# A routed feed-forward on half visits: 64 slots of each of two experts on two column tiles, with gathered second weights

## The chip, the core and the metric

The kernel runs on one core of a Trainium2 chip, in float32 throughout. The metric is the device time of one execution in microseconds.

## What is computed

Input x is 4 batches of 256 tokens with 256 channels. A first part (a two-way decaying sum over tokens, a gate and a linear scan) gives x1 = x + attention; a second two-way sum gives the rows on which a router and a feed-forward work. The change is in the feed-forward:

```python
logits = x2 @ w_router.T              # 1024 tokens, 8 experts
scores = sigmoid(logits)
topk_w, topk_i = top_k(scores, 2);  topk_w /= sum(topk_w)
expert_out = (silu(x2 @ wg[e].T) * (x2 @ wu[e].T)) @ wd[e].T       # inner width 640
out = x1 + sum over the 2 chosen e of topk_w * expert_out
         + sum over 2 shared experts of the same, unweighted
```

## The kernel before, in words

Each engine has a program of its own (`block.sync`, `block.gpsimd`, `block.scalar`, `block.vector`, `block.tensor`), in an order written out by hand, and they meet on semaphores. Weights of the 8 routed and 2 shared experts are loaded once into `WE` (15 KB per partition and expert), four of them early, four late in space that the first part has used. The first part goes batch by batch; the shared experts of batch m are computed while batch m+1 is in the first part (L1018 gate and up, L1029 down; `shared_act`, L761 and L767, on VectorE).

After the last batch VectorE works out the routing (L844 to L918): for each token its two experts, and for each choice a slot, such that every expert's slots start at a multiple of 128. It writes the slot indices (`SLI`, L909), then for each tile of 128 slots its expert (`EJI`, L918). Then it does the last batch's shared activations, and GpSimd scatters 16 times 128 rows (a row is 256 channels, the first choice, two weights and the token number) to `slots` in DRAM (L423). TensorE in that time does the shared experts of the last batch.

The routed stage makes 23 visits (`NTILES` = 16 + 7), each one tile of 128 slots of one expert, in a software pipeline over two buffers p. For visit t:

- SP loads 128 slot rows from `slots` (L347, L355) when TensorE and VectorE are done with the buffer; `slot_x` on TensorE transposes them (L1103, for the first two L1085), ScalarE copies them to `XST` (L607, L621).
- `gate_up` on TensorE (L1114): 6 matmuls, 128 stationary columns of slots, 1280 columns of weights streaming, two halves of the contraction, into three PSUM banks.
- ScalarE: silu of the gate (L613). VectorE: the product with up (L940).
- `act_t`: TensorE transposes the product in 5 pieces (L1123), ScalarE copies the result to `GAT` (L617).
- `down` on TensorE (L1130): 5 matmuls of 256 columns. VectorE multiplies by each slot's weight (`weighted`, L947) and sets the token index (L948), and GpSimd adds the rows into `out` in DRAM by an indirect accumulating DMA (L432), one at a time: it waits for the landing of the one before.

TensorE's order is slot_x(t+1), act_t(t-1), gate_up(t), down(t-1), in a loop of two visits a turn after the first three. Slots without a token carry weights of 0 and a token number past the end. SP's last instructions are the loads of slots; GpSimd's are the accumulates.

## Time and profile before

| | us |
|---|---|
| runs, median (lowest, highest) of 3 | 361.18 (361.09, 364.83) |
| the profiled execution, its time | 361.75 |
| the profiled execution, its span | 360.0 |
| mean granted TensorE clock in it, share of full | 0.976 |

The span runs from the first instruction to the last in the profiled execution. PE is TensorE's matmuls, PEld its weight loads, DVE VectorE, ACT ScalarE, POOL GpSimd, SP SyncE; a q behind an engine is its sequencer or its DMA queue. `L1114` is a line of the kernel. q0 is the queue of GpSimd's DMAs, q1 that of SP's.

### The profile page before, as it was taken

The numbers are of one execution on the slowest core, as the hardware profiler recorded it, in microseconds if no ns is written. First come the engines' busy times: TensorE is split into PE (matmuls) and PEld (weight loads), VectorE is DVE, ScalarE is ACT, GpSimd is POOL, SyncE is SP. The second block draws the span as 40 slices with busy tenths as digits, with TensorE's granted clock in tenths as the row PEclk, the third lists the DMA queues.
The fourth block names the chain that finished last, engine by engine and source line by source line (L and its number), as shares of the span: only waits on it lengthen the run. The fifth ranks groups of instructions, "written<-read, shape, count | busy, mean of one in ns | idle before, by whom it ended". The sixth has DMA issues, their size and how long they took to land.

```text
span 360.0 us, 4708 instructions
## 1 busy us (share of the span) xinstructions
PE 311.9 (87%) x1337; PEld 235.5 (65%) x1338; DVE 187.7 (52%) x428; ACT 127.3 (35%) x234; POOL 69.7 (19%) x82
## 2 busy tenths in 40 slices
PE   0363959998998898899989999999999999999980
PEld 0242848876877687788846676667766776677660
DVE  5989889888999899684011123212222222122220
ACT  6043735865676567112041212221222222222210
POOL 5815000000000000057401111311131113111221
PEclk9996998999999999999999999999999999999996
DMA  8999930000000002995311311231123112321121
GB/s 257 441 338 366 426 163 0 0 31 0 0 0 29 0 1 92 391 375 212 103 46 30 46 29 29 42 46 30 29 42 45 30 29 34 50 33 29 29 24 20
DMA packets 15356, 35.28 MB, mean 98 GB/s; under 512 B 1649, under 2 KB 13041, under 8 KB 14065
## 3 DMA queue, kind: packets, MB, share of 16 engines
q1 hardware_dynamic: 11120, 29.86, 23.2%
q0 software_dynamic: 4080, 5.15, 9.4%
q10 hardware_dynamic: 144, 0.14, 0.3%
q8 instruction: 5, 0.08, 0.1%
q14 instruction: 7, 0.05, 0.0%
HBM read 25.62 MB, written 9.52 MB: 98 GB/s over the span
## 4 chain that ended last, share of the span: by engine, by line
PE 49%; DVE 24%; issue 8%; POOL 8%; ACT 6%; DMA 3%; DVEq 0%; ACTq 0%; SPq 0%; POOLq 0%
PE ps L1114 28%; PE ps L1130 13%; POOL slots L423 4%; DVE sb_weights L685 4%; DVE sb_weights L688 4%; PE ps L1123 3%; PE ps L1018 2%; DVE sb_weights L697 2%; DVE sb_gate_times_tanh L761 1%; PE ps L1103 1%; DVE sb_weights L718 1%; DVE sb_weights L702 1%; ACT L491 1%; ACT sb_z_first L493 1%; ACT sb_z_first L491 1%
## 5 line engine op out<-in xcount | busy, mean ns | idle before, releaser
L1114 PE MATMUL ps<-sb_weights,sb_slot_x_t 128*128 x276 | 102.8, 522 | 0.8 <-ACT sb_slot_x_t L621 0.7
L1114 PEld LDWEIGHTS ps<-sb_weights,sb_slot_x_t 128*128 128x128 f32 x276 | 50.7, 190 | 46.3 <-issue 45.2
L1018 PE MATMUL ps<-sb_x_t,sb_weights 128*128 128x256 f32 x320 | 73.0, 387 | 7.5 <-DVE sb_shared_act L767 7.5
L1018 PEld LDWEIGHTS ps<-sb_x_t,sb_weights 128*128 128x128 f32 x320 | 61.4, 194 | 17.3 <-DVE sb_shared_act L767 9.1
L940 DVE TENSOR_TENSOR sb_weights<-sb_weights,ps 128x640 f32<-128x640 f32 x23 | 18.9, 821 | 91.9 <-PE ps L1114 91.9
L432 POOL DMA_INDIRECT out<-sb_weights,sb_slot_token_idx x23 | 35.8, 1555 | 142.0 <-DVE sb_slot_token_idx L948 139.1
L1130 PE MATMUL ps<-sb_weights 128*128 x230 | 53.5, 380 | 0.9 <-ACT sb_weights L617 0.9
L1130 PEld LDWEIGHTS ps<-sb_weights 128*128 128x128 f32 x230 | 43.7, 190 | 6.9 <-issue 1.1
L1029 PE MATMUL ps<-sb_weights,sb_shared_act 128*128 128x256 f32 x160 | 37.0, 384 | 4.2 <-DVE sb_shared_act L767 4.2
L423 POOL DMA_INDIRECT slots<-sb_x_rows,sb_slot_idx x16 | 15.6, 977 | 128.6 <-DVE sb_slot_idx L909 124.0
L617 ACT COPY sb_weights<-ps 128x640 f32<-128x640 f32 x23 | 15.9, 692 | 69.5 <-PE ps L1123 69.5
L1029 PEld LDWEIGHTS ps<-sb_weights,sb_shared_act 128*128 128x128 f32 x160 | 29.9, 190 | 10.3 <-DVE sb_shared_act L767 6.6
L613 ACT ACTIVATE sb_weights<-ps 128x640 f32<-128x640 f32 x23 | 16.2, 703 | 56.9 <-PE ps L1114 56.9
L1037 PE MATMUL ps<-sb_weights,sb_ident 128*128 128x256 f32 x28 | 9.8, 523 | 23.2 <-DVE sb_weights L708 15.1
L947 DVE TENSOR_SCALAR sb_weights<-ps,sb_slot_weight 128x256 f32<-128x256 f32 x23 | 11.1, 484 | 34.5 <-PE ps L1130 34.5
L543 ACT ACTIVATE sb_tanh_gate<-ps 128x256 f32<-128x256 f32 x40 | 14.4, 377 | 34.3 <-PE ps L1018 17.7
L1037 PEld LDWEIGHTS ps<-sb_weights,sb_ident 128*128 128x128 f32 x28 | 7.5, 277 | 24.7 <-issue 14.8
L761 DVE SCALAR_TENSOR_TENSOR sb_gate_times_tanh<-sb_tanh_gate,ps 128x256 f32<-128x256 f32 x40 | 16.5, 413 | 4.9 <-ACT sb_tanh_gate L543 4.9
L688 DVE TENSOR_TENSOR_SCAN sb_weights<-sb_weights 128x515 f32<-128x515 f32 x16 | 18.8, 1216 | 0.4
L685 DVE TENSOR_TENSOR_SCAN sb_weights<-sb_weights 128x515 f32<-128x515 f32 x16 | 18.7, 1209 | 0.0
L767 DVE TENSOR_TENSOR sb_shared_act<-sb_gate_times_tanh,ps 128x256 f32<-128x256 f32 x40 | 16.8, 419 | 1.1
L1123 PE MATMUL ps<-sb_ident,sb_weights 128*128 128x128 f32 x115 | 16.4, 273 | 0.8 <-DVE sb_weights L940 0.8
(149 smaller groups left out, 292.7 us busy)
## 6 DMA issues: line engine op xcount, KB each, us to landing
sb_weights<-wall SPq DMA_DIRECT2D x10, 1920.0 KB, 14.0
slots<-sb_zero_row SPq DMA_DIRECT2D x1, 3120.0 KB, 26.1
sb_slot_rows<-slots SPq DMA_DIRECT2D x24, 130.0 KB, 2.1
out<-sb_base_rows SPq DMA_DIRECT2D x4, 256.0 KB, 2.1
sb_weights<-fT SPq DMA_DIRECT2D x1, 768.0 KB, 5.9
...
out<-sb_weights,sb_slot_token_idx POOLq DMA_INDIRECT x23, 3.8
...
```

Of the source, the lines that this page charges most:

```text
L423: g.indirect_dma_start(slots, bass.IndirectOffsetOnAxis(SLI[:, j:j + 1], axis=0), XR[:, tt, :], None).then_inc(s_rows_done, 16)
L432: g.indirect_dma_start(out, bass.IndirectOffsetOnAxis(TI[:, p:p + 1], axis=0), YB[:, p, :], None, compute_op=ALU.add).then_inc(s_acc, 16)
L685: last = v.tensor_tensor_scan(SBK[:, k, ::-1], D[L][:, ::-1], EK[:, k, ::-1], 0.0, ALU.mult, ALU.add)
L688: last = v.tensor_tensor_scan(SF[:, k, :], D[L], EK[:, k, :], 0.0, ALU.mult, ALU.add)
L761: v.scalar_tensor_tensor(TGG[:, c % 2, :], TG[:, c % 2, :], 1.0, PS[:, c % 4, 0:T], ALU.add, ALU.mult).then_inc(s_tgg_done, 1)
L940: v.tensor_tensor(GA, SG, psGU[p][:, I:2 * I], ALU.mult).then_inc(s_ga_done, 1)
L1018: last = mm(PS[:, c % 4, g * T:(g + 1) * T], WE[:, E + j, a0:a0 + P], X2T[:, hc, :], start=(hc == 0), stop=(hc == CC - 1))
L1029: last = mm(psB[:, tt * C:(tt + 1) * C], ACTS[:, j, ic, tt * P:(tt + 1) * P], WE[:, E + j, a0:a0 + C], start=False, stop=(j + tt + ic == N ...
L1037: mm(PS[:, 0, 0:T], IDENT[:, :], XA[:, 0, 0:T], start=True, stop=True)
L1114: last = mm(psGU[p][:, b0:b0 + n], XST[:, p, hc, :], wflat[:, bass.ds(e * WCOLS + (hc * GU + b0), n)], start=(hc == 0), stop=(hc == CC - 1))
L1123: last = nc.tensor.transpose(psA[:, ic * P:(ic + 1) * P], GA[:, ic * P:(ic + 1) * P], IDENT[:, :])
L1130: last = mm(psGU[p][:, GU:GU + C], GAT[:, ic * P:(ic + 1) * P], wflat[:, bass.ds(e * WCOLS + (DOWN + ic * C), C)], start=(ic == 0), stop=( ...
```

## The change

The experts' slots now start at multiples of 64. There are at most 39 halves of 64 slots, and a visit takes two in a row, 2t and 2t+1, which may belong to two experts: `NTILES` is 20. In each matmul of `gate_up` and `down` the first 64 slots are stationary in the left half of the array (PSUM partitions 0 to 63), with the first half's expert out of the resident `WE`; the last 64 in the right half, with weights of the second half's expert, which GpSimd gathers from DRAM for every visit, by row index `GI` = 128 x expert + partition: 128 rows of 10,240 B into `WBG[t % 2]` and 128 of 5,120 B into `WBD[t % 2]`. These buffers lie where the first part's weights, `Z1`, shared activations and shared expert weights were.

- GpSimd: the gathers of visit 0 (gate and up) between the scatters of the first and of the second choice; those of visit 1 and of both downs behind the scatters; then in visit t the gate and up of t+2 once gate_up(t) is done, the down of t+1 once down(t-1) is done, and then the accumulate of t-1.
- The turn of the activation leaves TensorE and ScalarE: VectorE does it with 16 transposes of 32 partitions by 160 elements (5 blocks of 32 x 32 each), 8 before `weighted(t-1)` and 8 after. `GAT` has two buffers. TensorE's order is slot_x(t+1), gate_up(t), down(t-1).
- As a visit may hold one token twice, first choices are accumulated into `out` and second choices into a second half of it (`TM`, `TK`; the second half is zeroed at the start along with the padding rows), and after the last visit one GpSimd DMA adds the second half to the first, 1 MB from DRAM to DRAM.
- The routing counts in halves (compare arrays of 128 and 320 elements in place of 64 and 192), and has a few short operations more, all behind the slot index.
- All loops over visits are straight code.

```diff
 DOWN = CC * GU
-NTILES = 2 * TT + E - 1
-NPAD = NTILES + 1
+HALF = P // 2
+NHALF = 2 * NTOK // HALF + E - 1
+NTILES = (NHALF + 1) // 2
+NHP = 2 * NTILES
+HPE = NTOK // HALF
 SEG = T + 1
+QUAD = 32
 W1 = CC * SEG + 1
 BEFORE_PROJECT = 6
...
+    WZ = sb("w_in_and_z_first", [P, DOWN])
+    WIN = WZ[:, 0:2 * CC * C].rearrange("p (g c n) -> p g c n", g=2, c=CC)
+    Z1 = WZ[:, 2 * CC * C:2 * CC * C + CC * T].rearrange("p (c t) -> p c t", c=CC)
+    WBG = [WZ[:, :], WE[:, E, 0:DOWN]]
...
+    WBD = [ACTS[:, 0, :, :].rearrange("p i t -> p (i t)"), WE[:, E, DOWN:WCOLS]]
...
+    GAT = [carve(dead, used2, I) for _ in range(2)]
...
+        sp.dma_start(out[NTOK:2 * NTOK + P, :].rearrange("(j p) c -> p j c", p=P),
+                     ZROW[:, 0:C].unsqueeze(1).to_broadcast([P, TT + 1, C])).then_inc(s_out_stored, 16)
...
-        with sp.Fori(1, NPAD // 2) as h:
-            for p in range(2):
-                t = sp.snap(2 * h + p)
-                sp.wait_ge(s_xt_done, t - 1)
-                sp.wait_ge(s_w_done, t - 1)
-                sp.dma_start(XS[:, p:p + 1, :], tiles[:, bass.ds(t, 1), :]).then_inc(xs[p], 16)
+        for t in range(2, NTILES):
+            sp.wait_ge(s_xt_done, t - 1)
+            sp.wait_ge(s_w_done, t - 1)
+            sp.dma_start(XS[:, t % 2, :], tiles[:, t, :]).then_inc(xs[t % 2], 16)
...
-        g.iota(ZROW[:, ROW - 1:ROW], [[0, 1]], base=NTOK, channel_multiplier=1, **exact).then_inc(s_zrow, 2)
-        g.iota(XR[:, :, ROW - 1], [[P, TT]], base=0, channel_multiplier=1, **exact).then_inc(s_tokc, 1)
+        g.iota(ZROW[:, ROW - 1:ROW], [[0, 1]], base=2 * NTOK, channel_multiplier=1, **exact).then_inc(s_zrow, 1)
+        g.memset(ZROW[:, C:C + 1], -1.0).then_inc(s_zrow, 1)
+        g.iota(XR[:, :, ROW - 1], [[P, TT]], base=NTOK, channel_multiplier=1, **exact).then_inc(s_tokc, 1)
...
-        for k in range(2):
-            for tt in range(TT):
-                j = k * TT + tt
-                g.indirect_dma_start(slots, bass.IndirectOffsetOnAxis(SLI[:, j:j + 1], axis=0),
-                                     XR[:, tt, :], None).then_inc(s_rows_done, 16)
-
-        def accumulate(t, p, first=False):
+
+        def scatter_rows(k, tt):
+            j = k * TT + tt
+            g.indirect_dma_start(slots, bass.IndirectOffsetOnAxis(SLI[:, j:j + 1], axis=0),
+                                 XR[:, tt, :], None).then_inc(s_rows_done, 16)
+
+        def second_gate_up(t):
+            g.indirect_dma_start(WBG[t % 2], None, wall_gu,
+                                 bass.IndirectOffsetOnAxis(GI[:, t:t + 1], axis=0)).then_inc((s_bg_a, s_bg_b)[t % 2], 16)
+
+        def second_down(t):
+            g.indirect_dma_start(WBD[t % 2], None, wall_dn,
+                                 bass.IndirectOffsetOnAxis(GI[:, t:t + 1], axis=0)).then_inc((s_bd_a, s_bd_b)[t % 2], 16)
+
+        def accumulate(t):
             pool.wait_ge(s_y_done, t + 1)
-            if not first:
+            if t:
                 pool.wait_ge(s_acc, 16 * t)
-            pool.sem_inc(s_turn, 1)
             pool.wait_ge(s_out_stored, 16 * (B + 1))
-            g.indirect_dma_start(out, bass.IndirectOffsetOnAxis(TI[:, p:p + 1], axis=0), YB[:, p, :],
+            g.indirect_dma_start(out, bass.IndirectOffsetOnAxis(TI[:, t % 2:t % 2 + 1], axis=0), YB[:, t % 2, :],
                                  None, compute_op=ALU.add).then_inc(s_acc, 16)
 
-        accumulate(0, 0, first=True)
-        with pool.Fori(0, NTILES // 2) as h:
-            for k in range(2):
-                accumulate(2 * h + (1 + k), (1 + k) % 2)
+        for tt in range(TT):
+            scatter_rows(0, tt)
+        pool.wait_ge(s_gi, 1)
+        pool.wait_ge(s_gate_i, B)
+        pool.wait_ge(s_rc1, B)
+        second_gate_up(0)
+        for tt in range(TT):
+            scatter_rows(1, tt)
+        pool.wait_ge(s_gu_done, (B - 1) * NSH * IC + IC)
+        second_gate_up(1)
+        pool.wait_ge(s_down_done, B)
+        second_down(0)
+        second_down(1)
+        for t in range(NTILES):
+            if t + 2 < NTILES:
+                pool.wait_ge(s_up_done, t + 1)
+                second_gate_up(t + 2)
+            if t:
+                if t + 1 < NTILES:
+                    pool.wait_ge(s_dn_done, t)
+                    second_down(t + 1)
+                accumulate(t - 1)
+        accumulate(NTILES - 1)
         pool.wait_ge(s_acc, 16 * NTILES)
+        pool.dma_start(out[0:NTOK, :], out[NTOK:2 * NTOK, :], accum_op=ALU.add,
+                       max_dma_last_dim=4096).then_inc(s_comb, 16)
+        pool.wait_ge(s_comb, 16)
...
         def slot_x(t, p):
             act.wait_ge(s_xt_done, t + 1)
-            act.wait_ge(s_at_done, t - 1)
             act.wait_ge(s_up_done, t - 1)
             a.copy(XST[:, p, :, :].rearrange("p c n -> p (c n)"), psX).then_inc(s_xst_done, 1)
 
-        def silu(t, p, first):
+        def silu(t, p):
             act.wait_ge(s_gate_done, t + 1)
-            if not first:
+            if t:
                 act.wait_ge(s_ga_done, t)
             a.activation(SG, psGU[p][:, 0:I], ACT.Silu).then_inc(s_sg_done, 1)
-
-        def act_t(t):
-            act.wait_ge(s_at_done, t + 1)
-            a.copy(GAT, psA).then_inc(s_att_done, 1)
 
         for t, ps in ((0, psI), (1, psR)):
             act.wait_ge(s_xt_done, t + 1)
             a.copy(XST[:, t, :, :].rearrange("p c n -> p (c n)"), ps[:, 0:C]).then_inc(s_xst_done, 1)
         base_rows(B - 1, B)
-        silu(0, 0, True)
-        with act.Fori(0, NTILES // 2) as h:
-            for k in range(2):
-                t = act.snap(2 * h + (1 + k))
-                p = (1 + k) % 2
-                act_t(t - 1)
-                slot_x(t + 1, 1 - p)
-                silu(t, p, False)
-        act_t(NTILES - 1)
+        silu(0, 0)
+        for t in range(1, NTILES):
+            if t + 1 < NTILES:
+                slot_x(t + 1, (t + 1) % 2)
+            silu(t, t % 2)
...
+        halves = EJF[:, :].rearrange("p (t h) -> p h t", h=2)
+        v.tensor_scalar(GIF[:, :], halves[:, 1, :], float(P), PIO[:, 0:1], ALU.mult, ALU.add).then_inc(s_r_gi, 1)
+        dve.wait_ge(s_r_gi, 1)
+        v.tensor_copy(GI[:, :], GIF[:, :]).then_inc(s_gi, 1)
         v.tensor_copy(EJI[:, :], EJF[:, :]).then_inc(s_ej_done, 1)
+        for h in range(2):
+            last = v.tensor_copy(EJV[h * HALF:(h + 1) * HALF, :], halves[h * HALF:(h + 1) * HALF, h, :])
+        last.then_inc(s_ejv, 1)
...
-        def weights(t, p, loads):
-
-            dve.wait_ge(xs[p], loads)
-            c1 = (slice(t, t + 1) if isinstance(t, int) else bass.ds(t, 1))
-            v.tensor_scalar(WM[:, c1], XS[:, p, C:C + 1], EJF[:, c1], XS[:, p, C + 2:C + 3], ALU.is_equal,
+        def weights(t, p):
+            dve.wait_ge(xs[p], 16 * (t // 2 + 1))
+            v.tensor_scalar(WM[:, t:t + 1], XS[:, p, C:C + 1], EJV[:, t:t + 1], XS[:, p, C + 2:C + 3], ALU.is_equal,
                             ALU.mult).then_inc(s_w0_done, 1)
-            v.tensor_copy(TK[:, c1], XS[:, p, C + 3:C + 4])
+            v.tensor_scalar(TM[:, t:t + 1], XS[:, p, C:C + 1], EJV[:, t:t + 1], -float(NTOK), ALU.is_equal,
+                            ALU.mult).then_inc(s_t0_done, 1)
+            dve.wait_ge(s_t0_done, t + 1)
+            v.tensor_tensor(TK[:, t:t + 1], TM[:, t:t + 1], XS[:, p, C + 3:C + 4], ALU.add).then_inc(s_tk_done, 1)
             dve.wait_ge(s_w0_done, t + 1)
-            v.tensor_tensor(WT[:, c1], WM[:, c1], XS[:, p, C + 1:C + 2], ALU.add).then_inc(s_w_done, 1)
-
-        def gate_up(t, p, first):
+            v.tensor_tensor(WT[:, t:t + 1], WM[:, t:t + 1], XS[:, p, C + 1:C + 2], ALU.add).then_inc(s_w_done, 1)
+
+        def gate_up(t, p):
             dve.wait_ge(s_sg_done, t + 1)
             dve.wait_ge(s_up_done, t + 1)
-            if not first:
-                dve.wait_ge(s_at_done, t)
+            if t:
+                dve.wait_ge(s_att_done, t)
             v.tensor_tensor(GA, SG, psGU[p][:, I:2 * I], ALU.mult).then_inc(s_ga_done, 1)
 
-        def weighted(t, p, wait_acc):
+        def act_t(t, p, slot_quads):
+            dve.wait_ge(s_ga_done, t + 1)
+            if t >= 2:
+                dve.wait_ge(s_dn_done, t - 1)
+            for q in slot_quads:
+                for r in range(P // QUAD):
+                    src = GA[q * QUAD:(q + 1) * QUAD, :].rearrange("p (i r j) -> p i r j", r=P // QUAD, j=QUAD)
+                    dst = GAT[p][r * QUAD:(r + 1) * QUAD, :].rearrange("p (i q j) -> p i q j", q=P // QUAD, j=QUAD)
+                    last = v.transpose(dst[:, :, q, :], src[:, :, r, :])
+            if q == P // QUAD - 1:
+                last.then_inc(s_att_done, 1)
+
+        def weighted(t, p):
             dve.wait_ge(s_dn_done, t + 1)
-            if wait_acc:
+            if t >= 2:
                 dve.wait_ge(s_acc, 16 * (t - 1))
-            c1 = (slice(t, t + 1) if isinstance(t, int) else bass.ds(t, 1))
-            v.tensor_scalar(YB[:, p, :], psGU[p][:, GU:GU + C], WT[:, c1], None, ALU.mult)
-            v.tensor_copy(TI[:, p:p + 1], TK[:, c1]).then_inc(s_y_done, 1)
-
-        weights(0, 0, 16)
-        gate_up(0, 0, True)
-
-        for t in (1, 2):
-            weights(t, t % 2, 16 * (t // 2 + 1))
-            gate_up(t, t % 2, False)
-            weighted(t - 1, (t - 1) % 2, False)
-        with dve.Fori(1, NTILES // 2) as h:
-            for k in range(2):
-                t = dve.snap(2 * h + (1 + k))
-                p = (1 + k) % 2
-
-                weights(t, p, (h + (1 + k)) * 16)
-                gate_up(t, p, False)
-                weighted(t - 1, 1 - p, True)
-        weighted(NTILES - 1, (NTILES - 1) % 2, True)
+            v.tensor_scalar(YB[:, p, :], psGU[p][:, GU:GU + C], WT[:, t:t + 1], None, ALU.mult)
+            dve.wait_ge(s_tk_done, t + 1)
+            v.tensor_copy(TI[:, p:p + 1], TK[:, t:t + 1]).then_inc(s_y_done, 1)
+
+        dve.wait_ge(s_ejv, 1)
+        for t in range(NTILES):
+            weights(t, t % 2)
+            gate_up(t, t % 2)
+            act_t(t, t % 2, range(0, 2))
+            if t:
+                weighted(t - 1, (t - 1) % 2)
+            act_t(t, t % 2, range(2, 4))
+        weighted(NTILES - 1, (NTILES - 1) % 2)
...
+        bg, bd = (s_bg_a, s_bg_b), (s_bd_a, s_bd_b)
+
+        def first_expert(t):
+            return pe.value_load(EJI[0:1, 2 * t:2 * t + 1], min_val=0, max_val=E - 1)
+
+        def slot_x(t, p):
+            pe.wait_ge(xs[p], 16 * (t // 2 + 1))
             pe.wait_ge(s_xst_done, t)
             for cc in range(CC):
                 last = nc.tensor.transpose(psX[:, cc * P:(cc + 1) * P], XS[:, p, cc * P:(cc + 1) * P], IDENT[:, :])
             last.then_inc(s_xt_done, 1)
 
-        def gate_up(t, p, wait_y):
-            e = expert(t)
+        def gate_up(t, p):
+            e = first_expert(t)
             pe.wait_ge(s_xst_done, t + 1)
+            pe.wait_ge(bg[p], 16 * (t // 2 + 1))
             for b0 in range(0, GU, 512):
-                if b0 == 1024 and wait_y:
+                if b0 == 1024 and t >= 2:
                     pe.wait_ge(s_y_done, t - 1)
                 n = min(512, GU - b0)
                 for hc in range(CC):
-                    last = mm(psGU[p][:, b0:b0 + n], XST[:, p, hc, :], wflat[:, bass.ds(e * WCOLS + (hc * GU + b0), n)],
+                    a0 = hc * GU + b0
+                    mm(psGU[p][0:HALF, b0:b0 + n], XST[:, p, hc, 0:HALF], wflat[:, bass.ds(e * WCOLS + a0, n)],
+                       start=(hc == 0), stop=(hc == CC - 1))
+                    last = mm(psGU[p][HALF:P, b0:b0 + n], XST[:, p, hc, HALF:P], WBG[p][:, a0:a0 + n],
                               start=(hc == 0), stop=(hc == CC - 1))
                 if b0 == 512:
                     last.then_inc(s_gate_done, 1)
             last.then_inc(s_up_done, 1)
 
-        def act_t(t):
-            pe.wait_ge(s_ga_done, t + 1)
+        def down(t, p):
+            e = first_expert(t)
+            pe.wait_ge(s_att_done, t + 1)
+            pe.wait_ge(bd[p], 16 * (t // 2 + 1))
             for ic in range(IC):
-                last = nc.tensor.transpose(psA[:, ic * P:(ic + 1) * P], GA[:, ic * P:(ic + 1) * P], IDENT[:, :])
-            last.then_inc(s_at_done, 1)
-
-        def down(t, p):
-            e = expert(t)
-            pe.wait_ge(s_att_done, t + 1)
-            for ic in range(IC):
-                last = mm(psGU[p][:, GU:GU + C], GAT[:, ic * P:(ic + 1) * P],
-                          wflat[:, bass.ds(e * WCOLS + (DOWN + ic * C), C)], start=(ic == 0), stop=(ic == IC - 1))
+                a0 = ic * C
+                mm(psGU[p][0:HALF, GU:GU + C], GAT[p][:, ic * P:ic * P + HALF],
+                   wflat[:, bass.ds(e * WCOLS + (DOWN + a0), C)], start=(ic == 0), stop=(ic == IC - 1))
+                last = mm(psGU[p][HALF:P, GU:GU + C], GAT[p][:, ic * P + HALF:(ic + 1) * P],
+                          WBD[p][:, a0:a0 + C], start=(ic == 0), stop=(ic == IC - 1))
             last.then_inc(s_dn_done, 1)
 
         pe.wait_ge(s_act_done, B * NSH * IC)
-        gate_up(0, 0, False)
+        gate_up(0, 0)
         pe.wait_ge(s_base, B)
         pe.wait_ge(s_xst_done, 2)
-        for t in (1, 2):
-            slot_x(t + 1, (t + 1) % 2, 16 * ((t + 1) // 2 + 1))
-            act_t(t - 1)
-            gate_up(t, t % 2, t == 2)
+        for t in range(1, NTILES):
+            if t + 1 < NTILES:
+                slot_x(t + 1, (t + 1) % 2)
+            gate_up(t, t % 2)
             down(t - 1, (t - 1) % 2)
-        with pe.Fori(1, NTILES // 2) as h:
-            for k in range(2):
-                t = pe.snap(2 * h + (1 + k))
-                p = (1 + k) % 2
-
-                slot_x(t + 1, 1 - p, (h + 2) * 16)
-                act_t(t - 1)
-                gate_up(t, p, True)
-                down(t - 1, 1 - p)
-        act_t(NTILES - 1)
         down(NTILES - 1, (NTILES - 1) % 2)
```

`wall_gu` and `wall_dn` hold the routed experts' weights once more, as one row for each expert and partition.

## Rows read from the trace of the kernel before

**Rows 1.** Page of the profile: the span, and the busy tenths in 40 slices

```profile
span 360.0 us, 4708 instructions
...
PE   0363959998998898899989999999999999999980
...
DVE  5989889888999899684011123212222222122220
...
DMA  8999930000000002995311311231123112321121
```

**Rows 2.** Chain that ended last, in order of time: start us, us, what

```profile
174.06 0.96 POOL slots L423
175.32 2.53 DMA slots<-sb_x_rows,sb_slot_idx
178.24 2.29 DMA sb_slot_rows<-slots
181.75 4.57 PE ps L1114 x12
...
202.77 4.30 PE ps L1114 x12
207.07 2.16 PE ps L1130 x10
209.44 0.55 PE ps L1123 x5
209.99 4.30 PE ps L1114 x12
...
344.28 2.17 PE ps L1130 x10
```

**Rows 3.** Windows, 255 to 344.28 us: length, busy of each engine, clock, DMA share, GB/s

```profile
255.00:344.28 89.28, 89.28 (x358) 60.43 (x357) 21.76 (x72) 20.74 (x37) 19.38 (x13) 1.00 0.25 37
```

**Rows 4.** Timeline around the start of the routed stage: start us, us, engine, line

```profile
168.66 8.80 PE L1029 MATMUL ps<-sb_weights,sb_shared_act 128*128 128x256 f32 x40
...
177.87 0.80 SPq L347 DMA_DIRECT2D sb_slot_rows<-slots  x2
```

**Rows 5.** Groups by line from 255 to 360 us: xcount | busy us, mean ns | idle

```profile
L1114 PEld LDWEIGHTS ps<-sb_weights,sb_slot_x_t 128*128 128x128 f32 x151 | 27.8, 190 | 24.8 <-issue 24.1
...
L432 POOL DMA_INDIRECT out<-sb_weights,sb_slot_token_idx x15 | 23.3, 1550 | 82.4 <-DVE sb_slot_token_idx L948 79.4 <-DMA out<-sb_weights,sb_slot_token_idx 3.0
L940 DVE TENSOR_TENSOR sb_weights<-sb_weights,ps 128x640 f32<-128x640 f32 x13 | 10.7, 821 | 49.9 <-PE ps L1114 49.9
```

**Rows 6.** Timeline of VectorE in the routing, 150.9 to 151.7 us

```profile
150.99 0.36 DVE L860 TENSOR_TENSOR sb_onehot<-sb_iota_e,sb_top_idx 128x64 f32<-128x64 f32 x2
151.39 0.22 DVE L864 TENSOR_TENSOR sb_chosen<-sb_onehot 128x64 f32<-128x64 f32 x1
```

**Rows 7.** Timeline of the last visits, 339.9 us to the end

```profile
339.93 0.27 DVE L929 TENSOR_SCALAR sb_slot_weight_tmp<-sb_slot_rows,sb_tile_expert 128x1 f32 x1
...
340.31 0.16 DVE L933 TENSOR_TENSOR sb_slot_weight<-sb_slot_weight_tmp,sb_slot_rows 128x1 f32 x1
...
346.57 0.48 DVE L947 TENSOR_SCALAR sb_weights<-ps,sb_slot_weight 128x256 f32<-128x256 f32 x1 [1.38 <-PE ps L1130]
346.97 0.14 DVE L948 CAST sb_slot_token_idx<-sb_slot_token 128x1 uint32 x1
...
348.01 1.55 POOL L432 DMA_INDIRECT out<-sb_weights,sb_slot_token_idx  x1 [5.57 <-DVE sb_slot_token_idx L948]
...
352.54 1.55 POOL L432 DMA_INDIRECT out<-sb_weights,sb_slot_token_idx  x1 [2.98 <-DMA out<-sb_weights,sb_slot_token_idx]
```

**Rows 8.** DMA queues, 30 to 50 us: packets, MB, share of 16 engines

```profile
q1 hardware_dynamic: 612, 7.79, 92.7%
```

**Rows 9.** DMA queues, 255 to 340 us

```profile
q0 software_dynamic: 1728, 1.57, 17.0%
q1 hardware_dynamic: 1727, 1.60, 7.3%
```

More of the change, by code:

```diff
@@ L49, with build @@
 EXP_LIM = float(np.exp(np.float32(LIM)))
-def build(nc, ctx, xT, fT_d, params, winT, wgateT, wrT, wall, slots, out):
+def build(nc, ctx, xT, fT_d, params, winT, wgateT, wrT, wall, wall_gu, wall_dn, slots, out):
     def sem(name):
@@ L181, in build @@
     s_tokc = sem("tokc")
-    s_turn = sem("turn")
+    s_gi = sem("second_rows")
+    s_t0_done = sem("is_first")
+    s_tk_done = sem("slot_target")
+    s_comb = sem("choices_added")
+    s_r_gi = sem("r_gi")
+    s_ejv = sem("slot_experts")
+    s_bg_a = sem("second_gate_up_a")
+    s_bg_b = sem("second_gate_up_b")
+    s_bd_a = sem("second_down_a")
+    s_bd_b = sem("second_down_b")
     def sb(name, shape, dt=F32):
@@ L208, in build @@
     XST = sb("slot_x_t", [P, 2, CC, P])
-    WT = sb("slot_weight", [P, NPAD])
-    WM = sb("slot_weight_tmp", [P, NPAD])
-    TK = sb("slot_token", [P, NPAD])
+    WT = sb("slot_weight", [P, NTILES])
+    WM = sb("slot_weight_tmp", [P, NTILES])
+    TK = sb("slot_token", [P, NTILES])
+    TM = sb("slot_token_tmp", [P, NTILES])
     TI = sb("slot_token_idx", [P, 2], U32)
@@ L229, in build @@
     SLI = sb("slot_idx", [P, 2 * TT], U32)
-    EJF = sb("tile_expert", [P, NPAD])
-    EJI = sb("tile_expert_i", [P, NPAD], I32)
+    EJF = sb("half_expert", [P, NHP])
+    EJI = sb("half_expert_i", [P, NHP], I32)
+    EJV = sb("slot_expert", [P, NTILES])
+    GIF = sb("second_rows_f", [P, NTILES])
+    GI = sb("second_rows", [P, NTILES], U32)
+    PIO = sb("iota_p", [P, 1])
     WS = sb("weight_sum", [P, TT])
     IOE = sb("iota_e", [P, TT, E])
-    IO128 = sb("iota_128", [P, E, E])
-    IOJ = sb("iota_tiles", [P, NPAD, E])
+    IO64 = sb("iota_64", [P, E, HPE])
+    IOJ = sb("iota_halves", [P, NHP, E])
     MASK = sb("scan_mask", [P, E, TT])
@@ L857, in _ @@
         dve.wait_ge(s_r_ixf, 1)
-        dve.wait_ge(s_tri1, 4)
+        dve.wait_ge(s_tri1, 5)
         for k in range(2):
@@ L896, in _ @@
         dve.wait_ge(s_r_ct, 2)
-        v.tensor_scalar(ST[:, :], ST[:, :], float(P), -1.0, ALU.mult, ALU.add).then_inc(s_r_ct, 1)
+        v.tensor_scalar(ST[:, :], ST[:, :], float(HALF), -1.0, ALU.mult, ALU.add).then_inc(s_r_ct, 1)
         dve.wait_ge(s_r_ct, 3)
@@ L1093, in _ @@
         wflat = WE[:, :, :].rearrange("p e n -> p (e n)")
-        def expert(t):
-            c1 = (slice(t, t + 1) if isinstance(t, int) else bass.ds(t, 1))
-            return pe.value_load(EJI[0:1, c1], min_val=0, max_val=E - 1)
-        def slot_x(t, p, loads):
-            pe.wait_ge(xs[p], loads)
+        bg, bd = (s_bg_a, s_bg_b), (s_bd_a, s_bd_b)
[3 more added lines that the diff above has]
+            pe.wait_ge(xs[p], 16 * (t // 2 + 1))
             pe.wait_ge(s_xst_done, t)
@@ L1176, in weights @@
         return np.concatenate([gu, dn], axis=2)
+    routed = weights(L0_ffn_wg, L0_ffn_wu, L0_ffn_wd)
     arrays = {
@@ L1188 @@
         "wrT": arr(arr(L0_ffn_w_router).T),
-        "wall": arr(np.concatenate([weights(L0_ffn_wg, L0_ffn_wu, L0_ffn_wd),
-                                    weights(L0_ffn_sg, L0_ffn_su, L0_ffn_sd)], axis=0)),
+        "wall": arr(np.concatenate([routed, weights(L0_ffn_sg, L0_ffn_su, L0_ffn_sd)], axis=0)),
+        "wall_gu": arr(routed[:, :, 0:DOWN].reshape(E * P, DOWN)),
+        "wall_dn": arr(routed[:, :, DOWN:WCOLS].reshape(E * P, IC * C)),
     }
@@ L1194 @@
             for k, a in arrays.items()}
-    slots = nc.dram_tensor("slots", [NPAD * P, ROW], F32, kind="Internal").ap()
-    out = nc.dram_tensor("out", [NTOK + P, C], F32, kind="ExternalOutput").ap()
+    slots = nc.dram_tensor("slots", [NTILES * P, ROW], F32, kind="Internal").ap()
+    out = nc.dram_tensor("out", [2 * NTOK + P, C], F32, kind="ExternalOutput").ap()
     with ExitStack() as ctx:
         build(nc, ctx, args["xT"], args["fT"], args["params"], args["winT"], args["wgateT"],
-              args["wrT"], args["wall"], slots, out)
+              args["wrT"], args["wall"], args["wall_gu"], args["wall_dn"], slots, out)
     r = run_bass_kernel_spmd(nc, [arrays], core_ids=[0])
```

26 lines of the change are left out of this document (11 added, 15 removed).

## The prediction

> **What bounds the kernel now.** I read the slices of the page first [rows 1]: up to slice 5 the DMA engines are full, then the work goes through the engines, and from slice 20 on only TensorE is full (9 in every slice), VectorE and ScalarE stand at 1 to 2 tenths, DMA at 1 to 5. The chain of waits [rows 2] says the same of the routed stage: from 181.75 to 346.45 us it is TensorE nearly without a break. The stretch 255 to 344.28 us has TensorE busy for 89.28 of 89.28 us at a granted clock of 1.00, its full level of 2.4 GHz [rows 3]. One visit (128 slots) is a period: gate and up 4.30, down 2.16, turning the activation 0.55, and the turn of the next rows, which ends at 209.44 where down ended at 209.23, 0.21; the next visit's gate and up starts at 209.99, 7.22 us after the last [rows 2]. There are 23 visits. Ahead of the stage the chain is GpSimd's 16 row scatters, issued 1.26 us apart (174.06 to 175.32), their landing at 177.85, the load of the first slots at 177.87 and the landing at 180.53 [rows 2, 4]; the shared expert's matmuls end at 177.46, just ahead of it [rows 4].
>
> **The visits.** NTILES goes from 23 to 20 (39 halves of 64, in pairs), whatever the routing. In a visit each matmul is split in two: 64 stationary columns of one expert on PSUM partitions 0 to 63, 64 of the other on 64 to 127, each streaming as many columns as the whole did. So the count of matmuls doubles, and all hangs on whether the pair runs side by side. No row of before shows a column tile. Lower end: side by side, so 4.30 + 2.16 as now, with turning of the next rows 0.21: 6.67. Upper end: one after the other, 8.60 + 4.32 + 0.21 = 13.13. In the program each matmul is two records (12 records for 6 matmuls in rows 2), so the order is A1 A2 B1 B2; A2 can run beside B1, and B2 beside the next A1, but the first and last of a group stand alone. That is one 256-column record (2.16 / 10 = 0.22) for gate and up, and one for down: 0.43. Going from whole-width transposes to tiles and back may expose two loads of about 0.1. I take half of 0 to 0.65: 0.33, so a TensorE visit of 7.0 us. The loops become straight code; a loop's turn costs nothing to be won in 7.22, and fetching longer code is taken as hidden. I take this end because nothing in the data path argues against it, and the weight loads (190 ns each) already lie wholly under matmuls [rows 3, 5]: TensorE as a supply isn't short of issue.
>
> The Trainium skill, in "TensorE: Matmul & The Clock Gate" (Part 3, packing small matmuls), tells of three column tiles measured at 2.38 times one; an estimate by the same efficiency of 79% would make the pair 6.46 / 0.79 = 8.2 and a visit 8.4 us. The same part says that "LDWEIGHTS overlaps with in-flight MATMULs only when row_grp differs"; both tiles here use all rows. The trace disagrees for whole-width loads: they overlap matmuls of the same rows with TensorE never idle [rows 3, 5]. What it would do to tiles is the second rival. "TensorEngine Tiling (Array Packing)" (key properties) says a change of tiling mode drains the engine; my 0.33 is of that kind, but comes from rows.
>
> **VectorE.** The five TensorE transposes (0.55) and ScalarE's eviction behind them go, and 16 VectorE transposes of 32 x 160 take their place. None is in the trace. Per element: 128x640 takes 821 ns [rows 5] and a 128x64 op pair 0.36 for two, 0.22 for a single one less its overlap [rows 6], so some (821 - 220) / 576 = 1.04 ns per element, and 0.14 per 64-element op in a row. For 160: 0.14 + 96 x 1.04 ns = 0.24 in a row, or 0.22 + 0.10 = 0.32 if each one's fixed part shows; double the element rate would give 0.41. I take 0.25, next to the lower end since the 16 don't wait on each other: 4.0 us. A visit of VectorE: slot weights now 339.93 to 340.47 = 0.54 for three operations [rows 7], with one more and one more wait 0.8; the product 0.82 + 0.05 [rows 5]; 4.0; the weighted rows 346.57 to 347.11 = 0.54 plus a wait, 0.6 [rows 7]. Sum 6.3, under 7.0. Latency: down(t) now comes after gate and up(t+1), so from the end of gate and up(t) there are 7.0 us for 0.87 + 2.0 + 0.6 (weighted(t-1), whose down has ended by 2.4) + 2.0 = 5.5. Cover 1.5 us; it is gone at 0.29 per transpose, where VectorE's own sum passes 7.0 too.
>
> **DMA.** Each visit gathers the second half's weights: 128 rows of 10,240 B and of 5,120 B, 1.97 MB. Weight loads alone move 7.79 MB in 92.7% of 20 us [rows 8], 420 GB/s: 4.7 us. The accumulate and the slot rows remain: 17.0% and 7.3% of 85 us over 12 visits, 1.2 and 0.5 us each [rows 9]. Sum 6.4 of 7.0 us: it fits, as long as gathers of GpSimd's queue run like these loads; below 1.97 / (7.0 - 1.7) = 370 GB/s the DMA is the bound. Bounds: 420 GB/s, and the 110 GB/s of the same queue's 1 KB accumulates (131 KB in 1.2 us). I take the former, by packet size. The gate/up gather has from the end of gate and up(t) to the start of gate and up(t+2), 9.4 us, for issue 1, landing about 2, transfer 3.1 and what is ahead of it. GpSimd issues three per visit: 0.96 + 0.96 + 1.55 [rows 2, 5], 3.5 of 7.0, in line: behind its wait for a landed accumulate (3.8 us now, some 6 behind a gather) stand the next gathers; it still ends 1 us before the next is due.
>
> **Start.** One gather is issued between the two groups of scatters: 1.27 us on the chain. A second gather (1.31 MB) and two of 0.66 MB are issued right behind the last scatter and share the DMA engines with the load of the first slots: between 0 and 3 us; I take 1.5. The routed stage starts at 181.75 + 1.27 + 1.5 = 184.5. Its semaphores (second-expert rows, gates and reciprocals of the last batch) are up by then: the slot index is done before 156 us, and the rows' two short operations follow it. The longer routing arrays (320 for 192 elements) and three more short operations lie after the slot index; they hold the shared expert's VectorE work back by some 0.7 us, covered by the scatters, which end 0.4 + 1.3 us later than its matmuls [rows 2, 4]; the zero fill of out grows by 1.05 MB, 2.5 us of a DMA stretch that nothing needs until 155 us.
>
> **End.** Gate and up(0) 4.8, gate and up(1) 4.7 with no down between, 0.3 waiting for the first turned activation, then 18 periods of 7.0: last gate and up ends at 184.5 + 9.8 + 126 = 320.3. Now it ends at 344.28 [rows 2]. From there: turned at 5.5, down to 8.1, weighted 8.7, issue 9.6 (0.9 from 347.11 to 348.01), landed 13.3 (3.74), 0.8 to the next issue [rows 2, 7]. New there: out[second half] is added to out, 1.05 MB from DRAM to DRAM. At the accumulate's 110 GB/s that is 9.6 + 2.6 = 12.2 us, at 420 GB/s 2.5 + 2.6 = 5.1; larger pieces should help, the read and rewrite shouldn't: I take 10. Then 3.7 to the end as now (352.54 + 3.75 = 356.3 to 360.0). Sum 13.3 + 0.8 + 10 + 3.7 = 27.8, against 15.7 now.
>
> **Sum.** 320.3 + 27.8 = 348.1 us of span; against 360.0 this is 3 visits of 7.22 (-21.7), 18 periods 0.22 shorter (-4.0), the first spacing shorter (-1.3), the start +2.8, the end +12.1, rounding aside. The profiled execution took 361.75, 1.75 over its span, and 0.57 over the median of the runs, so 349.3 to 349.9 as a median. I say 350.
>
> **Rivals.**
> (a) Slower: the two tiles take turns, all of it in TensorE's matmuls of the routed stage. Then 184.5 + 9.0 + 8.8 + 18 x 13.13 + 30.4 + 1.75 = 471 us. For: nothing in the trace shows two matmuls at once; against: nothing that forbids it. It decides from 7.6 us per visit (12 us of gain over 19 periods), less than a tenth of the way to 13.13. Chance 0.17.
> (b) Slower: they overlap, but each record waits for its own half-width load, half of 190 ns [rows 5], on 22 to 44 records: 2.1 to 4.2 us a visit, 9.1 to 11.2, so 388 to 426 us. Whole-width loads show no such gap. The skill's rule on row groups, above, points here. Chance 0.11.
> (c) VectorE binds: at 0.32 per transpose 7.4 us a visit and 357 us, at 0.41 8.9 and 384. For: 32-partition operations have as much fixed cost as full ones. Chance 0.14.
> (d) The gathers bind: at 300 GB/s 6.6 + 1.7 = 8.3 us a visit, 373 us. For: DMA would be at 6.4 of 7.0 already, and GpSimd waits in line. Chance 0.10. The skill's "SBUF — State Buffer" (the trap of VectorE blocking DMA) has GpSimd's descriptor writing shut out during some VectorE modes; if transposes were one of them, an estimate for this case would be 6.3 + 3.5 = 9.8 us a visit. The trace's overlap of the two is too small to judge.
> That the change would not cut visits isn't a rival: 20 is written into the program.
>
> **Numbers.** My forecast has 0.48, with an own range of 337 (no drain 6.67, add at 5, start +1.3) to 358. Range 335 to 415: (a) and the top of (b) stay out, 0.20. A measurement here tells 1% from no change, so faster is under 357.6: 0.44 of the forecast and 0.06 of (c) and (d), 0.50; same 0.10; slower 0.40.
>
> **What would show it.** Right: 20 groups of 24 + 20 matmul records, starts 7.0 apart; VectorE transposes at 0.25 and VectorE near 90% in the stage; DMA slices at 9 with about 300 GB/s; gate and up never waiting for a gather; a tail of 28 us. Wrong: matmul groups of 8.6 us; TensorE idle before down with VectorE transposes as releaser; TensorE idle before gate and up with a gather as releaser; a final add far from 10 us.

## The result, and the profile after

| | before | after |
|---|---|---|
| median of 4 runs, us | 361.47 | 406.34 (398.11 to 414.46) |
| ratio of the comparison, 95% interval | | 1.106 [1.090, 1.121] |
| profiled execution, span, us | 360.0 | 408.0 |

The change is slower by 11%, where 350 us was forecast. The four runs of the new kernel took 398.11, 402.80, 409.88 and 414.46 us; the ratio rests on the two lower ones (400.5 in the mean, 39 us over the kernel before), and the profiled execution is that of 409.88. Its trace thus shows some 9 us more than the ratio does.

The page after, the lines that answer to [rows 1], with TensorE's granted clock in tenths of its full 2.4 GHz:

```profile
span 408.0 us, 5118 instructions
...
PE   0437979889899989975859595969889884959400
...
DVE  5898899989889978400767676767899893767600
...
PEclk9995999999999999996989898989999996989865
DMA  8999800000000199755466767575798884563142
```

TensorE was full in the routed stage; now it goes 5, 9, 5, 9, and VectorE is near full only from about 285 to 335 us. No engine is the bound over the whole stage: something makes them wait for each other. The chain of waits names it (start us, us, what; here from 223 to 250 us, which answers to the period in [rows 2]):

```profile
223.63 5.54 DMA sb_slot_rows<-slots
229.17 0.04 issue
229.21 0.45 PE ps L1158 x2
229.68 0.38 ACT sb_slot_x_t L656
230.07 1.01 PE ps L1171
231.10 0.83 PE ps L1171
...
234.99 0.42 PE ps L1171
235.46 0.71 ACT sb_weights L662
...
236.38 0.83 DVE sb_weights L989
...
243.94 0.16 DVE sb_slot_weight L982
244.16 6.20 DMA sb_slot_rows<-slots
```

One round takes 20.5 us (223.63 to 244.16) and holds two visits. SP may load the slot rows of visit t+2 only when VectorE has taken visit t's weights out of the buffer (L982), and that instruction stands behind the 16 transposes of visit t-1. TensorE is free for the rows at 225.40, 1.8 us behind the issue of their load, and then stands idle for 3.81 us (timeline; the bracket has the idle time before the record):

```profile
229.21 0.44 PE L1158 MATMUL ps<-sb_ident,sb_slot_rows 128*128 128x128 f32 x2 [3.81 <-DMA sb_slot_rows<-slots]
```

The load needs 5.5 to 6.2 us in these lines, where the median was 2.1 ahead of the change; it shares the DMA engines with the gathers, and without them (e2 below) the median is 2.1 again. TensorE has its transposes of those rows (L1158) in front of the next gate and up, and waits:

```profile
PE ps L1158 <- DMA sb_slot_rows<-slots: 29.2, 9, 6.8
PE ps L1185 <- DVE sb_weights L999: 4.8, 9, 1.9
```

These are TensorE's two largest waits from 190 to 378 us (total us, times, longest). After six of the nine waits for slot rows, those of 3.1 to 6.8 us, the first records come 0.85 us apart and not 0.43: the granted clock has fallen to the lower of its two levels, 1.2 GHz, and the page's clock goes to 8 again and again in the stage. After the three others, of 0.7 to 1.5 us, it has not. Four records at 0.42 us more each make 1.7 us a wait, some 10 us in all.

The column tiles work as hoped. From the timeline, two tiles of one visit (start us, us):

```profile
239.22 0.59 PE L1171 MATMUL ps<-sb_weights,sb_slot_x_t 128*64 x1
239.23 0.59 PE L1173 MATMUL ps<-sb_weights,sb_slot_x_t 128*64 128x512 f32 x1
239.65 0.59 PE L1171 MATMUL ps<-sb_weights,sb_slot_x_t 128*64 x1
239.66 0.59 PE L1173 MATMUL ps<-sb_weights,sb_slot_x_t 128*64 128x512 f32 x1
```

The pair starts 0.01 us apart, and the next pair 0.43 us later (239.22, 239.65), as long as one whole-width record took.

Where the 48 us between the two profiled spans come from, in three stretches:

| us | first gate and up starts | last product (VectorE) starts | end |
|---|---|---|---|
| before | 181.75 | 344.37 | 360.0 |
| after | 189.58 | 377.21 | 408.0 |
| difference by stretch | +7.8 | +25.0 | +15.2 |

The end of the chain, and the final add from its issue to its landing in the page's DMA part (KB, us):

```profile
384.37 0.68 PE ps L1185
...
389.01 3.83 DMA out<-sb_weights,sb_slot_token_idx
392.84 0.29 issue
393.13 1.02 POOL out L487
...
out<-out POOLq DMA_DIRECT2D x1, 1024.0 KB, 8.0
```

### The profile page after: what moved, and what is told of

Same layout as the page of the kernel before. It is cut to its first block, busy times and chain, and to the rows that moved or that the text cites. A ratio compares the mean times of both kernels' runs of the same rounds, so it can differ in the third digit from the quotient of the medians.

```text
span 408.0 us, 5118 instructions
## 1 busy us (share of the span) xinstructions
PE 302.2 (74%) x1588; PEld 192.6 (47%) x1588; DVE 293.7 (72%) x754; ACT 110.0 (27%) x204; POOL 106.0 (26%) x122
## 4 chain that ended last, share of the span: by engine, by line
DVE 39%; PE 17%; DMA 16%; issue 11%; ACT 7%; POOL 7%; DVEq 0%; SPq 0%; ACTq 0%; POOLq 0%
DVE sb_weights L999 13%; DMA sb_slot_rows<-slots 13%; PE ps L1171 12%; DVE sb_weights L726 3%; POOL slots L444 3%; DVE sb_weights L729 3%; DVE sb_weights L989 2%; DVE sb_gate_times_tanh L802 2%; DVE sb_weights L738 2%; ACT sb_weights L662 2%; DVE sb_weights L1007 1%; PE ps L1083 1%; ACT L541 1%; PE ps L1158 1%; DVE sb_weights L759 1%
## 5 line engine op out<-in xcount | busy, mean ns | idle before, releaser
L999 DVE STREAM_TRANSPOSE sb_weights<-sb_weights 32x160 f32<-32x160 f32 x320 | 107.5, 336 | 5.1
L1171 PE MATMUL ps<-sb_weights,sb_slot_x_t 128*64 x240 | 101.6, 578 | 4.3 <-ACT sb_slot_x_t L656 3.4
L1072 PEld LDWEIGHTS ps<-sb_x_t,sb_weights 128*128 128x128 f32 x320 | 60.1, 190 | 15.2 <-DVE sb_shared_act L808 7.4
L1171 PEld LDWEIGHTS ps<-sb_weights,sb_slot_x_t 128*64 128x64 f32 x240 | 34.0, 149 | 65.4 <-issue 62.5
L1173 PE MATMUL ps<-sb_w_in_and_z_first,sb_slot_x_t 128*64 128x512 f32 (+1 forms) x120 | 56.6, 630 | 0.0
L1185 PE MATMUL ps<-sb_weights 128*64 x200 | 48.3, 390 | 10.1 <-DVE sb_weights L999 10.0
L444 POOL DMA_INDIRECT slots<-sb_x_rows,sb_slot_idx x16 | 15.7, 981 | 128.5 <-DVE sb_slot_idx L950 124.0
L1173 PE MATMUL ps<-sb_weights,sb_slot_x_t 128*64 128x512 f32 (+1 forms) x120 | 45.1, 525 | 0.0
L1185 PEld LDWEIGHTS ps<-sb_weights 128*64 128x64 f32 x200 | 27.2, 140 | 27.9 <-issue 16.1
L1158 PE MATMUL ps<-sb_ident,sb_slot_rows 128*128 128x128 f32 x36 | 8.1, 309 | 29.2 <-DMA sb_slot_rows<-slots 29.2
L1091 PE MATMUL ps<-sb_weights,sb_ident 128*128 128x256 f32 x28 | 10.8, 563 | 23.7 <-DVE sb_weights L749 15.7
L448 POOL DMA_INDIRECT sb_w_in_and_z_first<-wall_gu,sb_second_rows x10 | 9.7, 971 | 59.9 <-PE ps L1173 59.6
L1187 PE MATMUL ps<-sb_weights 128*64 128x256 f32 x100 | 24.7, 396 | 0.0
L1187 PE MATMUL ps<-sb_shared_act,sb_weights 128*64 128x256 f32 x100 | 23.7, 384 | 0.0
```

Of the source, the lines that this page charges most:

```text
L444: g.indirect_dma_start(slots, bass.IndirectOffsetOnAxis(SLI[:, j:j + 1], axis=0), XR[:, tt, :], None).then_inc(s_rows_done, 16)
L999: last = v.transpose(dst[:, :, q, :], src[:, :, r, :])
L1072: last = mm(PS[:, c % 4, g * T:(g + 1) * T], WE[:, E + j, a0:a0 + P], X2T[:, hc, :], start=(hc == 0), stop=(hc == CC - 1))
L1171: mm(psGU[p][0:HALF, b0:b0 + n], XST[:, p, hc, 0:HALF], wflat[:, bass.ds(e * WCOLS + a0, n)], start=(hc == 0), stop=(hc == CC - 1))
L1173: last = mm(psGU[p][HALF:P, b0:b0 + n], XST[:, p, hc, HALF:P], WBG[p][:, a0:a0 + n], start=(hc == 0), stop=(hc == CC - 1))
L1185: mm(psGU[p][0:HALF, GU:GU + C], GAT[p][:, ic * P:ic * P + HALF], wflat[:, bass.ds(e * WCOLS + (DOWN + a0), C)], start=(ic == 0), stop=(ic ...
```

## Experiments

Theory: the slot rows are loaded late, because their issue waits behind VectorE's transposes and their landing is slow among the gathers. Rival 1: VectorE's transposes alone bind. Rival 2: the gathers' bandwidth binds. All of e1 to e10 start from the changed kernel.

**e1: VectorE takes the slot weights one visit earlier.** Nothing else moves.

```diff
+        weights(0, 0)
         for t in range(NTILES):
-            weights(t, t % 2)
+            if t + 1 < NTILES:
+                weights(t + 1, (t + 1) % 2)
             gate_up(t, t % 2)
```

> VectorE's slot weights of visit t+1 moved ahead of the product of visit t, so that SP may issue the load of slot rows t+3 about 6 us earlier; nothing else. Theory (the load of slot rows is issued late, behind 16 VectorE transposes, and lands late among the gathers): TensorE no longer waits for slot rows in front of its transposes (29 + 34 us of idle in the changed kernel go to under 5), visits go from about 9.9 to about 7.9 us, the sum of VectorE's work, and the time from about 400 to 365 to 372. Rival 1 (VectorE's transposes alone bind): under 3 us gained. Rival 2 (the gathers' bandwidth binds): under 5 us gained, TensorE now waits for gathers.

Measured: 372.63 us (371.77 to 376.01), 1.030 [1.021, 1.039] of before. One reorder took back 28 of the 39 us (to the two lower runs of the change), just short of the 365 to 372 us expected. TensorE's waits for slot rows inside the stage are gone; what stays, from 190 to 340 us:

```profile
PE ps L1187 <- DVE sb_weights L999: 10.0, 19, 1.9
PE ps L1173 <- ACT sb_slot_x_t L666: 0.6, 1, 0.6
```

and the chain has VectorE alone:

```profile
210.13 0.74 DVE sb_weights L989
210.90 0.33 DVE sb_weights L999
211.24 0.34 DVE sb_weights L999
...
217.09 0.27 DVE sb_slot_weight_tmp L975
```

The next product starts at 217.74, so a visit is 7.61 us, VectorE's own sum. Its transposes start 0.35 us apart (210.90, 211.24). The late issue is shown: the loads still land slowly, and TensorE doesn't wait for them in the stage:

```profile
DMA to landing us min/median/max: 2.2/6.2/8.3
```

Rival 1 holds for what is left: without the late rows VectorE binds.

**e2: without the gathers.** The gathers of visits 2 to 19 are left out, and TensorE waits only for those of 0 and 1.

```diff
                 pool.wait_ge(s_up_done, t + 1)
-                second_gate_up(t + 2)
...
-                    second_down(t + 1)
+                    if t + 1 < 2:
+                        second_down(t + 1)
```

> Leaves out the gathers from visit 2 on: visits use the weights gathered for visits 0 and 1 (the second halves' result is another one). Theory (late slot rows): their load lands in 2.1 instead of 5.6 us, visit pairs fall from 20.6 to 16 to 17 us, so 365 to 372 us, with VectorE close to full. Rival 2 (bandwidth): the same gain, but with a wait of TensorE for gathers in the changed kernel, which its trace does not show. Rival 1 (transposes alone): under 3 us.

Measured: 382.50 us (375.99 to 384.55), 1.042 [1.030, 1.054] of before. The two lower runs, 376 and 381, are some 22 us under the two lower ones of the change. The load of slot rows lands in 2.1 us at the median, as expected, but 365 to 372 us was expected, and the kernel is slower than e1, which keeps the gathers: TensorE still waits 9.0 us in 10 places for slot rows, and behind them for the copy (5.4 us in 13 places). So the late issue costs time even with a fast landing, and in e1 a slow landing costs none with an early issue: of the 28 us, some 22 go with either. That the gathers' bandwidth binds by itself falls: with the gathers in place neither e1, e3 nor e4 has TensorE waiting for one from 195 to 345 us.

**e3: half of the transposes.** Eight of 16 are left out (`for r in range(P // QUAD // 2)`).

> Leaves out 8 of the 16 VectorE transposes of a visit, so half of each turned activation is stale. VectorE's work falls by 8 x 0.35 = 2.8 us a visit to about 5.1. Theory (late slot rows): the load is issued 2.8 us earlier each time, and is still late by about 3 us every other visit in the slow stretches: pairs 15 to 17 us, 360 to 372 us, some waiting for slot rows left. Rival 1 (transposes alone bind): visits at TensorE's 7.0, about 350 us, no waiting for slot rows. Rival 2 (bandwidth): no gain over 5 us.

Measured: 371.76 us (369.77 to 372.82), within the 360 to 372 expected. Products start at 204.41 and 220.16, then 227.59 and 243.31: 15.7 us a pair, near 7.9 a visit, though VectorE now has only about 5 us of work in one. TensorE waits for slot rows 9 times, 7.9 us. With VectorE's work cut the visits are no shorter than in e1: here the late load binds, as the theory had it.

**e4: the turn back on TensorE.** 5 transposes and a ScalarE copy as before the change; tiles and gathers stay.

```diff
+        def act_t(t):
+            pe.wait_ge(s_ga_done, t + 1)
+            for ic in range(IC):
+                last = nc.tensor.transpose(psA[:, ic * P:(ic + 1) * P], GA[:, ic * P:(ic + 1) * P], IDENT[:, :])
+            last.then_inc(s_at_done, 1)
...
-            act_t(t, t % 2, range(0, 2))
...
-            act_t(t, t % 2, range(2, 4))
```

> The activation is turned as in the kernel before, by 5 TensorE transposes and a ScalarE copy; column tiles, gathers and the rest stay. VectorE falls to about 2.4 us a visit. Theory (late slot rows): the load is issued right after its buffer is free, TensorE is full again at 4.30 + 2.16 + 0.21 + 0.55 + 0.2 = 7.4 us a visit, 350 to 358 us. Rival 1 predicts the same; rival 2 (bandwidth) keeps it above 380; a fourth view, that switching between tiles and whole-width transposes costs much, gives 8 us or more a visit, over 365.

Measured: 367.47 us (366.61 to 369.51), 1.013 [1.005, 1.022]. That is 10 us over the top of what the theory gave. The visits aren't the main reason: most take 7.52, and from 202 to 332 us the mean is 7.63 and the longest 8.18, so the fourth view, 8 us or more for switching, falls too. From its chain:

```profile
204.19 0.37 PE ps L1155 x2
204.55 0.55 PE ps L1179 x5
205.10 0.57 PE ps L1168
...
211.71 0.37 PE ps L1155 x2
```

The excess lies ahead of the stage (first gate and up at 189.35, forecast 184.5) and behind it (26.4 us from the last product to the end, 15.6 before).

**e5 and e6: the start.** The three gathers behind the scatters wait for the first slots; e5 is e1 with this, e6 is e4 with e1's reorder and this.

```diff
+        pool.wait_ge(s_xs_a, 16)
+        pool.wait_ge(s_xs_b, 16)
         pool.wait_ge(s_gu_done, (B - 1) * NSH * IC + IC)
         second_gate_up(1)
```

> e1 and, besides, GpSimd waits for the landing of the first two loads of slot rows before it issues the gathers of visit 1 and of both downs. Theory: those loads land in 2 to 2.5 us instead of 6.3 and 8.2, so TensorE's first gate and up starts at 182 to 184 us instead of 189.4, and all of it stays: 366 to 368 against e1's 372.6; visits stay at 7.62 us, VectorE's sum. Rival: the gathers issued later make TensorE wait at visit 1 or at down 0, and the gain is under 2 us.

> e4 with the slot weights moved ahead as in e1 and the start as in e5. The visits of e4 take 7.52 us and some 7.6 to 8.2 where slot rows come late; with the load issued earlier all take 7.5, 1 to 2 us in sum, and the start gives 5 to 6: 360 to 362 us, level with the kernel before. Rival (late gathers bind once the slot rows don't): visits above 7.6, 364 or more.

Measured: e5 369.89 us (369.09 to 370.75), e6 364.08 (362.86 to 367.19) and 1.007 [1.004, 1.010] of before. The first loads land in 2.1 to 2.2 us where the change has 8.20 for the second (first block: after; second: e6):

```profile
180.03 8.20 DMA sb_slot_rows<-slots
...
189.58 1.11 PE ps L1171
```

```profile
178.96 2.09 DMA sb_slot_rows<-slots
...
183.37 9.13 DMA sb_slot_rows<-slots
```

In e6 the first gate and up starts at 182.81. But the third load, issued at 183.37, now falls among those gathers and takes 9.13 us; TensorE waits 5.4 us for it at visit 1. The 6 us won at the start became 2.7 (e5 under e1) and 3.4 (e6 under e4, with e1's reorder in it). Neither expectation named that.

**e7: without the final add.** e6 with the DMA that adds the second half of out left out.

> e6 with the final add of the second choices left out (the second choice's share is missing from the result). The final add is 8.0 us to landing plus 0.8 before it, all on the end: 8 to 10 us under e6, about 352. If it overlapped the last accumulates it would give under 3.

Measured: 357.35 us (355.04 to 358.90), 6.7 under e6, a little under the expectation of 8 to 10. From the last product to the end of the trace it is 17.9 us, where e6 has 26.3.

**e8: the turn shared out.** 3 pieces on TensorE, 2 in 16 VectorE transposes of 32 x 64.

```diff
-            for ic in range(IC):
+            for ic in range(3):
                 last = nc.tensor.transpose(psA[:, ic * P:(ic + 1) * P], GA[:, ic * P:(ic + 1) * P], IDENT[:, :])
...
+                    src = GA[q * QUAD:(q + 1) * QUAD, 3 * P:].rearrange("p (i r j) -> p i r j", r=P // QUAD, j=QUAD)
```

> e6 with the turn shared out: 3 of the 5 pieces by TensorE and ScalarE, the other 2 by 16 VectorE transposes of 32 x 64. TensorE has 7.5 - 0.22 = 7.3 us a visit, VectorE 2.4 + 16 x 0.25 = 6.4 if a transpose costs some 0.18 fixed and 1.04 ns per element: 357 to 359 us, 1% under the kernel before. If the fixed part is larger, as large as for 160 elements (0.35), VectorE takes 8.0 and it is slower than e6, about 370.

Measured: 363.51 us (361.83 to 366.77), 1.005 [1.001, 1.009]. Visits take 7.30 us (products at 216.41 and 223.72), as worked out. But 357 to 359 us was expected, and the gain over e6 is 0.6 in the medians, within their spread. VectorE's part of the turn is on the path after the last product: TensorE waits 3.1 us ahead of the last down, and from that product to the end it is 28.9 us, where e6 has 26.3. The 16 transposes of one visit, from the timeline:

```profile
189.09 3.98 DVE L1014 STREAM_TRANSPOSE sb_weights<-sb_weights 32x64 f32<-32x64 f32 x16
```

**e9 and e10: another start.** Visit 1's gather goes in among the scatters, the first down's behind the first two loads, the second's behind the third; e9 is e8 with this, e10 is e6 with it.

```diff
         for tt in range(TT):
             scatter_rows(1, tt)
+            if tt == TT // 2:
+                pool.wait_ge(s_gu_done, (B - 1) * NSH * IC + IC)
+                second_gate_up(1)
+        pool.wait_ge(s_xs_a, 16)
+        pool.wait_ge(s_xs_b, 16)
         pool.wait_ge(s_down_done, B)
         second_down(0)
+        pool.wait_ge(s_xs_a, 32)
         second_down(1)
```

> e8 with another start: the gather of visit 1 is issued in the middle of the second choice's scatters, the first down's gather after the first two loads of slot rows have landed, the second's after the third load has. In e5, e6 and e8 the third load landed late behind the gathers and TensorE waited 5.4 us at visit 1. Theory (slot rows queue behind gathers): that wait falls under 1.5 us, one more issue on the chain costs 1.3 (it was there before in another place, off the chain), so 3 to 4 us under e8: 359 to 361, level with or just under the kernel before (361.4). Rival: the wait moves to the down weights of visit 0, and nothing is gained.

> e6 with the same start. Visits of 7.52 as in e6 against 7.30 in e9: 360 to 362 us, some 1 to 4 us over e9 if the turn's share on TensorE counts fully (19 x 0.22 = 4.2, of which e6 against e8 showed only 0.6 in the medians).

Measured: e9 362.55 us as the median of 12, 1.000 [0.996, 1.004]; e10 363.36 (361.96 to 366.56), 1.004 [1.000, 1.008]. Ten of e9's runs took 360.66 to 366.02 us, one 368.54 and one 800.74; no trace of that one is kept, and its cause stays open. e9 is level with the kernel before, over the 359 to 361 expected: TensorE's wait at visit 1 fell from 5.4 to 3.6 us, not under 1.5, and it waits 0.7 us for a gather. The chain of e9 shows more:

```profile
174.52 0.98 POOL sb_weights L451
175.80 0.97 POOL slots L447
177.08 0.96 POOL slots L447
178.34 4.24 DMA slots<-sb_x_rows,sb_slot_idx
182.59 2.06 DMA sb_slot_rows<-slots
```

Behind the gather the last scatter lands in 4.24 us, not 2.5 as in [rows 2]. In the three places tried, something short behind the 1.3 MB is late. No version that computes the whole result beats the kernel before; e7 does by 1%, without the second choices.

## Why the prediction was wrong

The measured time lies between the 388 and 426 us of rival (b), but not by its mechanism: the tiles lose nothing to their loads. The step that failed is the load of the slot rows, to which its sum gives no wait, and which cost 28 us.

- **Slot rows: the step that failed, left out of the sum.** The forecast counted their load as 0.5 us of DMA, and no term has TensorE waiting for it. It should have asked what SP's wait hangs on: slot weights that the change puts behind 5.6 us of transposes in VectorE's line, and a landing that shares the engines with gathers. e1 shows the cost: 28 us. The 1.97 MB themselves were right: TensorE waits in the profiled change at no place for a gather, and e8 keeps visits of 7.30 us, with the DMA engines busy for 0.91 of the time from 277 to 325 us, 6.6 us a visit where the forecast had 6.4. So rival (d) fell. Their traffic is paid for by the short load, which has 1.8 us of lead.
- **VectorE: the term was mis-sized.** 0.25 us per transpose, measured 0.35: 16 x 0.35 = 5.6 us where 4.0 stood, and 7.6 a visit where 6.3 stood and 7.0 was TensorE's. The slope was right: 0.35 for 160 elements and 3.98 / 16 = 0.25 for 64 give 1.03 ns per element; the fixed part is 0.18, taken as 0.07 from operations on 128 partitions. Over 19 visits it costs 12 us, which alone made the forecast of 350 one of 362. That is rival (c), which had a chance of 0.14; its sign, TensorE idle before down with VectorE's transposes as releaser, stands in the profile after (4.8 us, 9 times), and in e1 it is what binds. The Trainium skill has a price nearby: "VectorE: DVE Perf Modes" (the three transpose paths) gives 311 ns for a 128x128 transpose in bf16. An estimate by the line above, for 128 elements of fp32, is 0.18 + 128 x 1.03 ns = 0.31 us; no run here has that shape or type.
- **Column tiles: the side was right, the picture of the overlap wasn't.** The lower end was taken, and rivals (a) and (b) fell. In e4, where TensorE is nearly full, a visit is 7.52 = 4.30 + 2.16 + 0.21 + 0.55 + 0.30. The forecast put 0.33 in the place of the 0.30, mostly for a first and a last record that stand alone in a group. None does: each pair starts together. The 0.30 lies at the two changes between whole-width transposes and tiles: the slot rows' two take 0.37 us where 0.22 was, and the first gate record 0.57 where the others take 0.42. That the sizes agree is luck. By the estimate from the speedup of three tiles, which the Trainium skill has ("TensorE: Matmul & The Clock Gate", packing small matmuls), the pair of groups would have taken 8.2 us; measured it is 6.46, with nothing lost in the pairs. Its sentence on row groups didn't decide here either: the tiles' half-width loads, which share all rows, left matmuls 0.43 us apart.
- **Start: mis-sized.** +2.8 forecast, +7.8 measured. The load of the first slots was given 0 to 3 us of sharing and took 5.9 more; the last scatter is issued 1.9 later, where 1.3 stood.
- **End: near in the sum, not in its terms.** +12.1 forecast, +15.2 measured. From the last product to the last landed accumulate it took 15.6 us where 13.2 stood: 1.6 of longer transposes, and a last down whose first records come at the lower clock. The final add took 8.0 to landing where 10 stood. From that landing to the end of the span it is 6.9 us, where 3.7 was carried over from before; in e7, which has no final add, it is still 6.8. The timelines show no instruction there, and what fills it stays open.
- **Sum.** 350 + 12 (VectorE) + 5 (start) + 3 (end) = 370, against 372.6 in e1, where the slot rows are in time. The 28 us of the slot rows, which are e1's own difference, bring it to 398, against 398 and 403. How many rounds run slowly differs within the profiled execution: pairs of visits take 20 to 21 us up to 277 us, 15.7 to 16.5 from there to 325, and then 23.6 and 20.6. In both kinds, but for the first round, the load is issued 0.4 to 0.6 us behind a gather of 1.3 MB; it lands in 4.8 to 8.5 us in the slow ones and in 2.4 to 3.2 in the others. What decides that stays open.
